# A GRU, differential-attention and mixture-of-experts kernel: one product of the recurrence moved to VectorE, nine projections of the next batch moved between stages, and the routing split by batch and rewritten with wide counts and scans

## The diff under test

Three things. First, in each GRU step the product z*h of the second half is made by VectorE instead of GpSimd, and ScalarE makes 1-z behind tanh instead of ahead of it. Second, projections 0 to 8 of the next batch are made inside the batch before: 0 to 3 between attention and norm's transposes, 4 and 5 behind the output projection, 6 behind the router and first shared products, 7 and 8 around the product with Rd. Buffers are laid out anew so that qT and kT are free by then. Third, the routing: exp, top 4 and marks of batch b-1 run between the multiplies of the shared expert of batch b; only the last batch's remain behind it. The counts come from two matmuls of 512 columns and scans, block and place from an integer shift and mask, and the marks of a pair's place are made for eight columns at once, those of its block 96 wide instead of 128. Constants are made ahead on GpSimd.

```diff
+        BY_ACT = (0, 1, 2, 3, 4, 5, 9, 11, 13, 15, 17, 19)
+        BY_DVE = tuple(n for n in range(NPJ) if n not in BY_ACT)
+        PJ_BANK = (0, 1, 0, 1, 0, 1, 2, 1, 2) + tuple(n % 2 for n in range(9, NPJ))
+
+        def evicted(b, n):
+            who = BY_ACT if n in BY_ACT else BY_DVE
+            return n in BY_ACT, b * len(who) + who.index(n) + 1
...
                     pool.wait_ge(turned_3, s1)
                     g.tensor_tensor(bq(pre3), bq_t(turned3), z_gi[:, :, :, u], ALU.add).then_inc(pre_3, 1)
-                    pool.wait_ge(z_B, s1)
-                    g.tensor_tensor(byB[:, :, 1], z_second, h[:, u % 2, 1, :, 1], ALU.mult).then_inc(B_parts, 1)
...
+                if b == 1:
+                    g.iota(iota_e[:], pattern=[[1, E]], base=0, channel_multiplier=0, **iz).then_inc(rq_e, 1)
+                if b == B - 1:
+                    pool.wait_ge(pj_pe, B * NPJ)
...
+                    ch2(g.memset(ltm[:], 0.0))
+                    g.memset(seg[:, :, 0:1], 0.0)
+                    ch2(g.affine_select(out=ltm[:], in_=ltm[:], compare_op=ALU.is_gt, fill=-1.0, base=0,
+                                        pattern=[[1, P]], channel_multiplier=-1))
+                    pool.sem_inc(rq_pool, 1)
...
             pe.wait_ge(h_kept, T)
-            for b in range(B):
-                if b:
-                    pe.wait_ge(free_b, b * 2)
-                for n in range(NPJ):
-                    if n >= 2:
-                        pe.wait_ge((pj_a, pj_d)[n % 2], b * (NPJ // 2) + n // 2)
+
+            def projected(b, n):
+                by_act, count = evicted(b, n)
+                pe.wait_ge(pj_a if by_act else pj_d, count)
+
+            def project(b, n):
+                if b < B:
                     for k in range(KD):
                         if n < 16:
                             l, r = wT[:, k, n * P:(n + 1) * P], hsT[:, b, k, :]
                         else:
                             l, r = hsT[:, b, k, (n - 16) * P:(n - 15) * P], wT[:, k, 4 * D:5 * D]
-                        last = mmul(K[n % 2][:], l, r, start=k == 0, stop=k == KD - 1)
+                        last = mmul(K[PJ_BANK[n]][:], l, r, start=k == 0, stop=k == KD - 1)
                     last.then_inc(pj_pe, 1)
-                pe.wait_ge(pj_a, b * (NPJ // 2) + NPJ // 2)
-                pe.wait_ge(pj_d, b * (NPJ // 2) + NPJ // 2)
+
+            for n in range(9):
+                if n >= 2:
+                    projected(0, n - 2)
+                if n == 7:
+                    projected(0, 3)
+                project(0, n)
+            for b in range(B):
+                for n in range(9, NPJ):
+                    if n == 9:
+                        projected(b, 7)
+                    elif n == 10:
+                        if b:
+                            pe.wait_ge(srd_a, b)
+                    else:
+                        projected(b, n - 2)
+                    project(b, n)
+                for n in (8, 18, 19):
+                    projected(b, n)
+                if b:
+                    pe.wait_ge(sy_a, b * QT)
...
+                pe.wait_ge(ex_ok, (b + 1) * NU * 4)
+                for n in range(4):
+                    if n >= 2 and b + 1 < B:
+                        projected(b + 1, n - 2)
+                    project(b + 1, n)
+                if b + 1 < B:
+                    projected(b + 1, 2)
+                    projected(b + 1, 3)
...
+                project(b + 1, 4)
+                project(b + 1, 5)
                 pe.wait_ge(y_ok, b * KD + KD)
+                if b + 1 < B:
+                    projected(b + 1, 4)
+                    projected(b + 1, 5)
...
+                pe.wait_ge(rt_a, b * QT + QT)
+                project(b + 1, 6)
...
+                project(b + 1, 7)
                 pe.wait_ge(sh_ok, b * 6 + 6)
-                pe.wait_ge(rt_a, b * QT + QT)
...
+                    projected(b + 1, 6)
+                project(b + 1, 8)
...
-            pe.wait_ge(rq_a, 3)
-            for m in range(MT):
-                mmul(K[0][:, m * E:(m + 1) * E], lt, msk[:, m, :], start=True, stop=False)
-                mmul(K[0][:, m * E:(m + 1) * E], ones, cmk[:, m, :], start=False, stop=True)
-            mmul(K[1][:, 0:E], ones, cmk[:, MT, :], start=True, stop=True).then_inc(rq_pe, 1)
-
-
+            pe.wait_ge(rq_m, 1)
+            flat = lambda ap: ap.rearrange("p e m -> p (e m)")
+            mmul(K[1][:], ones, flat(msk), start=True, stop=True)
+            mmul(K[0][:], ltm, flat(msk), start=True, stop=True).then_inc(rq_pe, 1)
+            pe.wait_ge(past_d, 1)
+            mmul(K[3][:, 0:NB], ones[0:E, :], past[0:E, :], start=True, stop=True).then_inc(past_pe, 1)
             for n in range(MT * TOPK):
                 pe.wait_ge(hot_ok, n + 1)
-                last = mmul(K[2][:, 0:P], at_place[:, n, :], in_block[:, n, :], start=n == 0, stop=n == MT * TOPK - 1)
...
+                last = mmul(K[2][:, 0:NB], at_place[:, n, :], in_block[:, n, :], start=n == 0, stop=n == MT * TOPK - 1)
...
                     av(z_second, pre3, ACT.Sigmoid).then_inc(z_B, 1)
-                    av(mixB[:, :, 1], pre3, ACT.Sigmoid, scale=-1.0)
                     act.wait_ge(B_sum, s1)
-                    av(byB[:, :, 0], sumB[:, :, 2], ACT.Tanh).then_inc(B_parts, 1)
+                    av(byB[:, :, 0], sumB[:, :, 2], ACT.Tanh)
+                    av(mixB[:, :, 1], pre3, ACT.Sigmoid, scale=-1.0).then_inc(B_parts, 1)
...
+            def exp_logits(b):
+                act.wait_ge(rx_d, b + 1)
+                rows = s_all[:, b * QT:(b + 1) * QT, :]
+                av(rows, rows, ACT.Exp).then_inc(rx_a, 1)
+
+            for b in range(B):
+                if b:
+                    exp_logits(b - 1)
+                for n in range(9, NPJ, 2):
+                    keep_projection(b, n)
...
+                keep_projection(b + 1, 0)
                 act.wait_ge(ms_ok, b + 1)
                 av(rsq[:], msq[:], ACT.Sqrt).then_inc(rs_ok, 1)
+                for n in range(1, 4):
+                    keep_projection(b + 1, n)
...
+                keep_projection(b + 1, 4)
+                keep_projection(b + 1, 5)
...
+                    dve.wait_ge(z_B, s1)
+                    v.tensor_tensor(byB[:, :, 1], z_second, h[:, u % 2, 1, :, 1], ALU.mult).then_inc(B_parts, 1)
...
+            def less_max(b):
+                rows = slice(b * QT, (b + 1) * QT)
+                dve.wait_ge(rt_a, b * QT + QT)
+                rc(v.tensor_reduce(rsm[:, 0, rows], lg[:, rows, :], AX.X, ALU.max))
+                v.tensor_tensor(s_all[:, rows, :], lg[:, rows, :], bc(one(rsm[:, 0, rows]), QT, E), ALU.subtract).then_inc(rx_d, 1)
+
+            def choose(b, piece):
+                rows = slice(b * QT, (b + 1) * QT)
+                pairs = slice(b * QT * TOPK, (b + 1) * QT * TOPK)
+                if piece == 0:
+                    dve.wait_ge(rx_a, b + 1)
+                    rc(v.tensor_reduce(rsm[:, 1, rows], s_all[:, rows, :], AX.X, ALU.add))
+                    rc(v.reciprocal(rsm[:, 2, rows], rsm[:, 1, rows]))
+                    rc(v.tensor_tensor(s_all[:, rows, :], s_all[:, rows, :], bc(one(rsm[:, 2, rows]), QT, E), ALU.mult))
+                elif piece == 1:
+                    for m in range(b * QT, (b + 1) * QT):
+                        last = v.max(mx8[:, m, :], s_all[:, m, :])
+                    rc(last)
+                elif piece == 2:
+                    for m in range(b * QT, (b + 1) * QT):
+                        last = v.max_index(ix8[:, m * 8:(m + 1) * 8] if len(ix8.shape) == 2 else ix8[:, m, :], mx8[:, m, :], s_all[:, m, :])
+                    rc(last)
+                elif piece == 3:
+                    v.tensor_copy(ixf[:, rows, :], ix8[:, b * QT * 8:(b + 1) * QT * 8].rearrange("p (m n) -> p m n", n=8) if len(ix8.shape) == 2 else ix8[:, rows, :])
+                    rc(v.tensor_reduce(rsm[:, 3, rows], mx8[:, rows, 0:TOPK], AX.X, ALU.add))
+                    rc(v.tensor_scalar(rsm[:, 3, rows], rsm[:, 3, rows], 1e-20, None, ALU.add))
+                elif piece == 4:
+                    dve.wait_ge(rq_e, 1)
+                    rc(v.reciprocal(rsm[:, 1, rows], rsm[:, 3, rows]))
+                    v.tensor_tensor(tw[:, rows, :], mx8[:, rows, 0:TOPK], bc(one(rsm[:, 1, rows]), QT, TOPK), ALU.mult)
+                    rc(v.tensor_tensor(hot[:, pairs, :].rearrange("p (m k) e -> p m k e", k=TOPK), iota_e.rearrange("p (o n e) -> p o n e", o=1, n=1).broadcast_to([P, QT, TOPK, E]),
+                                       ixf[:, rows, 0:TOPK].rearrange("p m (k o) -> p m k o", o=1).broadcast_to([P, QT, TOPK, E]), ALU.is_equal))
+                elif piece == 5:
+                    rc(v.tensor_reduce(msk[:, :, rows], hot[:, pairs, :].rearrange("p (m k) e -> p e m k", k=TOPK), AX.X, ALU.add))
...
+                keep_projection(b + 1, 6)
+                less_max(b)
                 for m in range(SFP // P):
                     dve.wait_ge(sl_ok, b * 6 + m + 1)
```

(169 more changed lines are left out.)

31 lines of the change are left out of this document (18 added, 13 removed).

## What the kernel has to compute

```python
def gru_cell(h, x):
    gi, gh = x @ W_ih + b_ih, h @ W_hh + b_hh
    i_r, i_z, i_n = jnp.split(gi, 3, axis=-1)
    h_r, h_z, h_n = jnp.split(gh, 3, axis=-1)
    r, z = sigmoid(i_r + h_r), sigmoid(i_z + h_z)
    n = jnp.tanh(i_n + r * h_n)
    return (1.0 - z) * n + z * h
...
# attention, per batch: q, k, v = hs @ wq.T, hs @ wk.T, hs @ wv.T   (wq, wk: 2*512 rows, wv: 512)
scores = einsum('bhqd,bhkd->bhqk', q, k) / math.sqrt(dh)
attn = softmax(scores + causal)
attn = attn[:, :nh] - attn[:, nh:] * lmbda
o = rmsnorm(einsum('bhqk,bhkd->bhqd', attn, v)) * (1.0 - L_INIT)
x = x + o @ wo.T
...
y = causal_conv4(x, cond)              # y feeds the experts, x + ... is the output
scores = softmax(y @ gate_w.T)         # 32 experts
tw, ti = jax.lax.top_k(scores, 4)
tw = tw / (tw.sum(-1, keepdims=True) + 1e-20)
rg, ru = y @ Rg.T, y @ Ru.T
# expert e, weight w_e:  w_e * ((silu(rg @ Ug.T @ Cg.T) * (ru @ Uu.T @ Cu.T)) @ Rd.T @ Ud.T @ Cd.T)
# shared expert: the same form on y with its own weights
out = x + sum over the chosen experts + shared
```

## The kernel as it stood

| what | before |
|---|---|
| time, median of 3 runs (lowest, highest) | 3283.63 us (3281.64, 3285.18) |
| the profiled execution: time, span | 3279.66 us, 3277.9 us |
| TensorE busy, share of the span | 2879.1 us, 88% |
| VectorE, ScalarE, GpSimd busy | 1648.5, 1102.0, 700.9 us |
| share of the chain that ended last: TensorE, VectorE, ScalarE, GpSimd | 40%, 30%, 8%, 7% |
| stores of the four batches' sums issued at | 2064.1, 2301.4, 2540.6, 2769.1 us |
| batch 2, projections to the start of attention (2301.42 to 2370.00): TensorE busy, granted clock | 68.11 us of 68.58, 1.00 |
| batch 2, tail (2458 to 2540): TensorE busy, granted clock | 62.40 us of 82.00, 0.84 |
| after the batches (2773.9 to 2860.0): TensorE, VectorE busy, granted clock | 43.22, 68.94 us of 86.10, 0.66 |
| batch 1, TensorE idle before the gate products (L658), the product with Rd (L663), the last products (L667) | 0.69, 1.41, 0.69 us |

### Its profile

How to read it: one execution, slowest core, us unless ns; L and a number is a source line. 1 busy time by engine, 2 the same in 40 slices (tenths; PEclk the granted TensorE clock), 3 DMA queues, 4 the chain that set the end, 5 groups by cost and what they waited for, 6 DMA issues and landing times.

```text
span 3277.9 us, 140963 instructions
## 1 busy us (share of the span) xinstructions
PE 2879.1 (88%) x61724; PEld 2168.3 (66%) x61724; DVE 1648.5 (50%) x6826; ACT 1102.0 (34%) x5057; POOL 700.9 (21%) x2811
## 2 busy tenths in 40 slices
PE   7999999999999999999999987987987976599990
PEld 6787787777877878877877544454454443477770
DVE  3565665655655655655656254063163174722225
ACT  2333333333333333333333152151151151033330
POOL 1222222222222222222222100000000000056550
PEclk9999999999999999999999998978978988699995
DMA  5101010010101010100100000000000000198888
GB/s 222 44 22 44 26 41 25 26 44 22 44 26 44 22 44 26 43 23 31 35 22 30 23 1 20 13 1 20 13 1 20 13 1 20 33 320 313 301 266 304
DMA packets 52570, 211.83 MB, mean 65 GB/s; under 512 B 7026, under 2 KB 9106, under 8 KB 49042
## 3 DMA queue, kind: packets, MB, share of 16 engines
q1 hardware_dynamic: 36242, 157.04, 13.4%
q0 software_dynamic: 13440, 41.98, 3.8%
q10 hardware_dynamic: 2304, 4.20, 0.3%
HBM read 146.56 MB, written 56.62 MB: 62 GB/s over the span
## 4 chain that ended last, share of the span: by engine, by line
PE 40%; DVE 30%; issue 11%; ACT 8%; POOL 7%; DMA 4%; POOLq 0%; SPq 0%; DVEq 0%; ACTq 0%
PE banks L494 12%; PE banks L580 8%; DVE arena L935 5%; ACT arena L753 3%; POOL arena L409 3%; ACT arena L760 3%; POOL arena L411 3%; DVE arena L943 3%; DVE arena L955 3%; DVE arena L939 3%; PE banks L706 3%; DVE arena L946 3%; DVE arena L950 2%; PE banks L592 2%; DVE arena L944 2%
## 5 line engine op out<-in xcount | busy, mean ns | idle before, releaser
L494 PE MATMUL banks<-arena 128*4 128x128 f32 x49152 | 1541.4, 273 | 86.6 <-issue 20.8
L494 PEld LDWEIGHTS banks<-arena 128*4 128x4 f32 x49152 | 1227.4, 87 | 369.8 <-DVE arena L955 203.4
L753 ACT ACTIVATE arena<-arena 128x16 f32<-128x16 f32 x512 | 116.2, 227 | 765.7 <-DVE arena L939 765.7
L935 DVE STREAM_TRANSPOSE arena<-banks 128x128 f32<-128x128 f32 x512 | 163.4, 319 | 406.1 <-PE banks L494 406.1
L500 PE MATMUL banks<-arena 128*32 128x128 f32 (+2 forms) x7208 | 338.3, 297 | 19.5 <-issue 11.8
L736 ACT ACTIVATE arena<-banks 128x512 f32<-128x512 f32 (+5 forms) x457 | 194.1, 431 | 372.8 <-PE banks L646 112.7
L580 PE MATMUL banks<-arena 128*128 128x512 f32 x640 | 275.7, 593 | 1.8 <-POOL arena L413 1.4
L407 POOL TENSOR_TENSOR arena<-arena 128x8 f32<-128x8 f32 x512 | 107.9, 211 | 656.4 <-ACT arena L753 642.7
L500 PEld LDWEIGHTS banks<-arena 128*32 128x32 f32 x7208 | 215.4, 111 | 22.8 <-issue 21.0
L580 PEld LDWEIGHTS banks<-arena 128*128 128x128 f32 x640 | 121.3, 190 | 154.0 <-issue 153.1
L955 DVE TENSOR_TENSOR_SCAN arena<-arena 128x16 f32<-128x16 f32 x512 | 98.8, 193 | 221.0 <-POOL arena L411 221.0
(11 more groups left out here) (195 smaller groups left out, 3784.2 us busy)
## 6 DMA issues: line engine op xcount, KB each, us to landing
arena<-comb_d SPq DMA_DIRECT2D x96, 640.0 KB, 6.8
arena<-experts_dram SPq DMA_DIRECT2D x32, 800.0 KB, 6.6
comb_d<-arena SPq DMA_DIRECT2D x32, 640.0 KB, 3.6
arena<-y_d SPq DMA_DIRECT2D x16, 1024.0 KB, 8.2
arena<-attn_w_dram SPq DMA_DIRECT2D x1, 6144.0 KB, 32.9
arena<-x_blocks_dram SPq DMA_DIRECT2D x16, 256.0 KB, 6.6
arena<-x_columns_dram SPq DMA_DIRECT2D x4, 1024.0 KB, 6.0
shx_d<-arena POOLq DMA_DIRECT2D x4, 1024.0 KB, 4.7
```

The lines of the kernel that those rows point to most:

```text
L494: last = mmul(group(n, j), h[:, u % 2, k // 2, :, 1].rearrange("p (b q) -> p b q", q=2)[:, :, k % 2], grouped(whh[:, k, n * D:(n + 1) * D] ...
L753: av(sig1[:, :, 2], pre1, ACT.Sigmoid).then_inc(A_in, 1)
L935: v.transpose(turned1[:].rearrange("p f b q -> p f q b"), in_chunks(K[0])).then_inc(turned_1, 1)
```

## A guess before measuring

The prediction took each of three stretches, recurrence, batches and routing, to be bounded by its own chain. Gains of 28 + 58 + 40 = 126 us gave about 3158 us, between 3136 and 3190 us.

## Measured

Faster: a run takes 4.0% less time than it did.

The changed kernel takes 3153.07 us (median of 4 runs, 3134.58 to 3156.49) against 3282.64 us before (median of 4, 3276.88 to 3285.18): a ratio of 0.9596, 95% interval 0.9557 to 0.9635. The profiled execution took 3153.05 us, with a span of 3151.2 us. TensorE is busy for 2856.7 us (91%), VectorE 1715.1, ScalarE 1124.7, GpSimd 595.2 us. In the chain that ended last TensorE's share rose from 40% to 48%.

What follows compares the result with a forecast made beforehand.

Steps and rivals of the forecast that it cites:

- The routing: First reduction to first pair marking: 57 us in series on VectorE leaves about 21; with grouped marking's 4, gain 40 us.
- the recurrence: 512 GRU steps: z*h on VectorE lets the scan of h start earlier, about 0.055 us a step, 28 us.
- the new order of ScalarE: GRU step: tanh ahead of 1-z, tanh starting near 1501.86 and 1-z ending near 1502.16, before the scan near 1502.18.
- The batches: Batches 1 to 3: nine of 20 projections move into the previous tail's gaps; some 17 us hidden each, 58 us with clock.
- 31 us from the front: Fronts of batches 1 to 3: nine projections, 36 products of 2x0.43 us, leave, taking 31 us a batch away.
- 13.7 of it back in the tail: Previous batch's tail: moved projections overrun its gaps by about 2.5 and 3.7 us, and the last three add about 7.5.
- The clock term: Tail: TensorE kept busy before output projection and router, which ran at a lowered clock, perhaps 3 us a batch more.

## Review

### Why the prediction was right, and where its steps were off

The kernel got 129.6 us faster, from 3282.64 to 3153.07 us; the prediction said 3158. The main cause is TensorE's idle time in the tails of the batches: nine of 20 projections of the next batch now fill it. With them put back in front, and everything else as changed, the kernel took 3221.96 us; its fronts (the projections ahead of attention, batches 1 to 3) were 92.7 us longer and its tails (from attention's end to the store) 25.7 us shorter, 67.0 us in all. The routing gave 39.9 us and the recurrence about 25.

**The recurrence, forecast at 28 us, gave about 25.** The forecast was that VectorE's product would come 0.055 us a step sooner than GpSimd's. (By the forecast's own times the scan would start 0.07 us earlier; 0.055 was less than they give.) A step went from 3.516 to 3.466 us, 0.050 us, 25.5 us in 511 steps; four other traces with the same recurrence show 3.474 to 3.480, 19 to 22 us. The part of the step that the change touches agrees in all five: over all 512 steps the scan of h starts 0.479 to 0.481 us after z, against 0.529 before, which is 25 us; what differs between the traces is the rest of the step. The cause is who makes the product. With the product back on GpSimd the step was 3.514 us and the kernel took 3182.3 us: GpSimd began 0.08 us after z and needed 0.21, VectorE 0.03 and 0.17. The Trainium skill's GPSIMD Engine Reference, section Engine selection, puts an elementwise operation of two inputs on VectorE and calls GpSimd about twice as slow at it; this trace agrees in direction but not in size, since at 8 elements 0.17 us stand against 0.21 and more than half of the difference is the start behind z. The step of the forecast that was off is the new order of ScalarE, tanh ahead of 1-z. It had tanh start 0.13 us after z, which it does, and 1-z end near 0.43 us after z, no later than the product allowed. But 1-z ends 0.45 us after z starts, 0.03 us behind the product, and so comes last. With 1-z ahead of tanh again, and the product on VectorE, the scan started after 0.449 us and a step took 3.452 us.

**The batches, forecast at 58 us, gave 57.5, and their parts were off in ways that cancelled.** The forecast's own terms, 31 us from the front, 13.7 of it back in the tail, and 3 for the clock, give 20.3 us a batch and 61 in all, not 58. The fronts lost 31.2 us each as forecast (69.7 to 38.5). The first three tails were to grow by 13.7 us less 3 for the clock; they grew by 8.7 on average (78.8 to 87.4). The clock term was undersized: behind filled gaps the transposes took 1.9 us instead of 3.7, the output projection 14.0 instead of 16.1, the router 8.0 instead of 9.7, together 5.5 us in batch 1 and 4.9 on average of the three batches. Without it the tails would have grown by 13.6 us, so the 13.7 was right. That this is the clock's is shown by the kernel with all projections in front and four useless ones in the first gap: they added 13.7 us of work and the tails got 1.9 us shorter. The granted clock over the tail of batch 1, from attention's end to the store, was 0.87 before and 0.99 after. The Trainium skill's page TensorE: Matmul & The Clock Gate, section What's actually happening, says that an idle array falls back to 1.2 GHz; the two traces agree, as 16 transposes took 3.67 us behind 12.06 us of idle, at a granted clock of 0.50, and 1.94 us behind 0.73 us, at 1.00.

What the forecast left out was attention, which it took as unchanged: the four together went from 341.7 to 349.6 us and took back 7.9 us. The last tail, whose gaps nothing fills, took another 2.4 us. That the total came out within 1 us of the forecast is therefore partly luck. In the three other traces of kernels with all nine projections moved the same four batches took 857.6, 871.7 and 879.8 us, which is 55.5 to 77.7 us less than before, and their attentions together 330.7, 341.2 and 348.5 us.

**Where the hidden time comes from.** With only projections 0 to 3 moved, the kernel took 3178.7 us, and front and tail of a batch together 134.2 us, against 149.0 with none moved and 125.9 with nine. So the gap at the norm carries 14.8 us a batch, and the five other projections, 17.2 us of work, give 8.3.

**The routing, forecast at 40 us, gave 39.9.** From the first reduction to the first marking 56.9 us became 21.2, where about 21 were forecast; marking and its matmuls went from 29.6 to 25.1 us. By their rows: choices 15.4 to 4.7 us, the 16 small sums gone (3.7), matmuls 14.5 to 4.1, counts and places 23.1 to 12.5. Not every wide form paid: the 16 multiplies by position took 3.32 us, the single one that replaced them 3.60. No run put the counts, the scans or the marking back; their share is read from the two timelines, where VectorE works them off one after the other, and all seven traces with the new routing take 51.8 or 51.9 us from the last store to the first gather, against 91.7. And one reason was wrong: the choices did not have to go between the shared expert's multiplies. With all of them behind the last batch's multiplies the kernel took 3148.04 us, with 51.9 us from the last store to the first gather, since VectorE waits there 14.7 us for the last exp anyway and three batches of choices need 14. What counts is that only a quarter of the choices depends on that exp.

**What stays open.** The attention of a batch takes either 81 to 85 us or 88 to 91 us, with VectorE and ScalarE equally busy. The busy times by stretch of the kernel after (columns: window, its length, then busy us and instructions of TensorE, its weight loads, VectorE, ScalarE, GpSimd, then granted clock, DMA share and GB/s), batches 1 and 2:

```profile
2087.00:2178.00 91.00, 80.12 (x427) 53.98 (x424) 53.26 (x113) 48.65 (x176) 0.00 (x0) 0.73 0.00 1
2305.00:2388.00 83.00, 69.57 (x428) 45.18 (x427) 53.16 (x113) 48.73 (x176) 0.00 (x0) 0.86 0.00 1
```

The long ones are those with the lower granted clock, 0.73 to 0.77 against 0.82 to 0.92 in the short ones. Of the 32 attentions in the eight traces 12 were long, in every place from batch 0 to 3, with and without the projections moved, so the traces do not show the change as their cause, nor what is. It is probably also why the runs of one kernel here lie up to 34 us apart, more than the recurrence's whole gain: with 1-z ahead of tanh the fastest run took 3124.0 us at a granted clock of 0.963 over the whole kernel, and the slowest 3157.8 us at 0.949. So the small effects above are read from stages and steps and not from medians.

### What to carry to other kernels

Independent TensorE work, placed in the gaps of a stage that waits for another engine, pays twice: it leaves the stage where TensorE is the limit, and the products behind the gap start at the full clock. Before splitting a serial piece of work to hide it, look for the idle time that the engine has right in front of it; only the part that depends on the last result needs care. In a loop of hundreds of short steps, 0.05 us is worth looking for, and every reordering in it needs the question which operand now ends last.

### What the hardware showed that was not expected

- Filling 12.1 us of idle with 13.7 us of useless products made the stage 1.9 us shorter on average, by the clock of what follows.
- VectorE's time depends on how its operand is laid out: a product of 2048 elements a partition took 2.29 us in the norm, with every operand read in order, and 3.60 us in the routing, where one operand is read 16 elements apart and repeated. Distance alone costs as much: the reduction of the marks, 2048 elements read 32 apart without repetition, took 3.62 us before, and one of 2048 elements in order 2.29, whether it makes 64 results or 256. The Trainium skill's page SBUF — State Buffer, in its note on SBUF "cachelines", says that reads which go on to a new 16-byte line each time pay for it; the rows agree, at a factor of 1.6.
- The same attention code ran at a granted clock of 0.73 in one batch and 0.86 in the next of the same execution, 91 against 83 us.
